# A ring of expert weights that overlays the trunk's memory: 24 places and two used once, seven loads issued one at a time

### What does this kernel compute?

```
x = x + tanh(g_xattn[0]) * attention0(layernorm(x), ctx)     # 16 heads of 32
x = x + tanh(g_ffn[0])   * quantised_ffn(layernorm(x))       # ternary weights, inner 2048
x = x + tanh(g_xattn[1]) * attention1(layernorm(x), ctx)     # a temperature per head, from a small MLP
# the mixture (its input is normalised too)
affinity = softmax(x @ gate_w.T)                             # 8 experts
gating, idx = top_k(affinity.T, 24)
h   = silu(x[idx] @ w_gate[e].T) * (x[idx] @ w_up[e].T)      # inner 2048, per expert
y_e = h @ w_down[e].T
x = x + tanh(g_ffn[1]) * scatter_add(gating * y_e at idx)
```

### What was edited?

The trunk's tensors are laid out by the time at which they die, so that four more blocks of the ring (20 to 23) and two blocks used once lie over the second attention's tensors. The first two pieces of the mixture (0 and 1) go to the blocks used once; the ring holds pieces 2 to 25. All 26 are issued within the trunk, each as soon as the tensors under it are dead: after the split of the tops (`parts_ready`), after the last scores (`turned_mm`), after the last weighing (`pv_mm`), after the output projection (`y_mm`). Seven loads (k from 13 to 19) each wait until the load before them has landed. The load of `gate_w` moves into the trunk. In the mixture, some small tensors take other places, the scatter matrices are made three pairs later, and the matmuls that only keep TensorE busy at its start go from 18 to 6.

```diff
-OWN, AFTER_FIRST, AFTER_VALUES, AFTER_FFN, AFTER_SECOND, AT_TOP = range(0, 7), range(7, 10), range(10, 15), range(15, 20), range(20, 22), range(22, 24)
+OWN, AFTER_FIRST, AFTER_VALUES, AFTER_FFN = range(0, 7), range(7, 10), range(10, 15), range(15, 20)
...
-MOE_SLOTS = [6, 0, 1, *AFTER_FIRST, 4, 3, *AFTER_FFN, *AFTER_VALUES, 5, 2, *AFTER_SECOND, *AT_TOP]
-NSLOT, TRUNK_PIECES = len(MOE_SLOTS), 19
+MOE_SLOTS = [6, 0, 1, *AFTER_FIRST, 4, 3, *AFTER_FFN, *AFTER_VALUES, 5, 20, 21, 22, 23, 2]
+NSLOT, TRUNK_SLOTS, ONCE = len(MOE_SLOTS), 19, 2
...
-                def expert_pieces(first, last, own_slots=True):
+                def expert_pieces(first, last, own_slots=True, one_by_one=False):
                     for k in range(first, last):
                         if own_slots:
                             sp.wait_ge(*released[HOLDER[MOE_SLOTS[k]]])
-                        S.load_expert_piece(sp, k)
+                        if one_by_one:
+                            sp.wait_ge(*S.expert_piece_in(k + ONCE - 1))
+                        S.load_expert_piece(sp, k + ONCE)
...
                 sp.wait_ge(kv_mm, NUNITS)
-                expert_pieces(13, 18, own_slots=False)
-                expert_pieces(18, TRUNK_PIECES)
+                expert_pieces(13, 18, own_slots=False, one_by_one=True)
+                expert_pieces(18, TRUNK_SLOTS, one_by_one=True)
+
+                sp.wait_ge(T1.parts_ready, 2)
+                expert_pieces(19, 20, own_slots=False, one_by_one=True)
+                sp.wait_ge(T1.turned_mm, DC * ROUNDS)
+                S.load_expert_piece(sp, 0)
+                expert_pieces(20, 21, own_slots=False)
+                sp.wait_ge(T1.pv_mm, DC * ROUNDS)
+                S.load_expert_piece(sp, 1)
+                expert_pieces(21, 22, own_slots=False)
+                sp.wait_ge(T1.y_mm, 1)
+                sp.wait_ge(Q.bias_added, 2)
+                expert_pieces(22, NSLOT, own_slots=False)
...
             def _(sp):
-                sp.dma_start(gwT[:].rearrange("p c e -> p (c e)"), A["gate_w"]).then_inc(gw_in, 16)
-                for n in range(TRUNK_PIECES, NSLOT):
-                    S.load_expert_piece(sp, n)
-                for n in range(NSLOT, NPIECES - 1):
+                for n in range(NSLOT + ONCE, NPIECES - 1):
                     sp.wait_ge(w_used, n - NSLOT + 1)
                     S.load_expert_piece(sp, n)
...
-                keep_busy(nc, S, ob, 18)
+                keep_busy(nc, S, ob, 6)
                 pe.wait_ge(xs_ready, 1)
...
-                        if (matrix, p) == ("up", 0):
+                        if (matrix, p) == ("up", SCATTER_AT):
                             scatter_rows()
...
         def expert_place(n):
-            return S.ring[MOE_SLOTS[n % NSLOT]]
+            return S.once[n] if n < ONCE else S.ring[MOE_SLOTS[(n - ONCE) % NSLOT]]
```

More of the change, by code:

```diff
@@ L441, in _ @@
                 sp.dma_start(S.bias_o[1][:], A["bo"][1].broadcast_to([P, D])).then_inc(bias_o_in, 16)
+                sp.dma_start(S.gwT[:].rearrange("p c e -> p (c e)"), A["gate_w"]).then_inc(S.gw_in, 16)
                 load("wo", 1)
@@ L1076, in mixture_stage @@
         sb, ps, sem = S.late, m.ps, m.sem
[L1077 to L1089, removed]
+        HT, SCATTER_AT = 2 * DOWN_LAG, 3
+        parts = S.once[0].rearrange("p (n b) -> p n b", n=4)
+        y_parts = S.once[1][:, 0:2 * D].rearrange("p (n d) -> p n d", n=2)
+        gated = S.once[1][:, 2 * D:2 * D + NE * 4 * ST].rearrange("p (e a s) -> p e a s", e=NE, a=4)
+        xe = S.xe[:].rearrange("p (c e s) -> p c e s", c=DC, e=NE)
+        xs = S.xs[:]
+        hT = S.xs[:].rearrange("p (n t s) -> p n t s", n=HT, t=4)
+        scatter = S.scatter[:].rearrange("p (e q) -> p e q", e=NE)
+        xT = S.scatter[:, 0:DC * NQ].rearrange("p (c q) -> p c q", c=DC)
+        upto, work, maskT = S.scatter[:, 4 * NQ:5 * NQ], S.scatter[0:NE, 5 * NQ:6 * NQ], S.scatter[0:NE, 6 * NQ:7 * NQ]
+        gwT, gw_in = S.gwT, S.gw_in
         exps, neg_top, total, aff = sb("exps", [P, NE]), sb("neg_top", [P, 1]), sb("total", [P, 1]), sb("aff", [P, NE])
@@ L1092, in mixture_stage @@
         mask, rank, slot = sb("mask", [P, NE]), sb("rank", [P, NE]), sb("slot", [P, CAP])
-        hot = sb("hot", [P, NE, CAP])
-        scatter = keys[:, 4 * BANK:4 * BANK + NE * NQ].rearrange("p (e q) -> p e q", e=NE)
+        hot = S.late_end("hot", [P, NE, CAP])
         both = sb("both", [P, ST])
@@ L1100, in mixture_stage @@
         y_banks = (yb, rb)
-        gw_in, xs_ready, xT_mm, xT_ready, logit_mm, top_ready, exp_done, aff_ready, affT_mm, mask_ready, mask_mm, mask_out, rank_mm, hot_ready, gated_ready, gather_mm, scat_mm, scat_out, dve_own, pool_own = (
-            sem(n) for n in ("gw_in", "xs_ready", "xT_mm", "xT_ready", "logit_mm", "top_ready", "exp_done", "aff_ready", "affT_mm", "mask_ready", "mask_mm",
+        xs_ready, xT_mm, xT_ready, logit_mm, top_ready, exp_done, aff_ready, affT_mm, mask_ready, mask_mm, mask_out, rank_mm, hot_ready, gated_ready, gather_mm, scat_mm, scat_out, dve_own, pool_own = (
+            sem(n) for n in ("xs_ready", "xT_mm", "xT_ready", "logit_mm", "top_ready", "exp_done", "aff_ready", "affT_mm", "mask_ready", "mask_mm",
                              "mask_out", "rank_mm", "hot_ready", "gated_ready", "gather_mm", "scat_mm", "scat_out", "dve_own", "pool_own"))
@@ L1139, in _ @@
                                allow_small_or_imprecise_dtypes=True).then_inc(pool_own, 1)
-                nc.gpsimd.memset(gated, 0.0).then_inc(zeros_done, 1)
                 nc.gpsimd.memset(xe[:, :, :, CAP:ST], 0.0).then_inc(zeros_done, 1)
-                nc.gpsimd.memset(hT[:, :, :, CAP:ST], 0.0).then_inc(zeros_done, 1)
                 nc.gpsimd.tensor_tensor(both[:], S.ident[:, 0:ST], S.ident[:, ST:2 * ST], ALU.add).then_inc(pool_own, 1)
@@ L1147, in _ @@
                     nc.gpsimd.tensor_tensor(both[:], both[:], S.ident[:, k * ST:(k + 1) * ST], ALU.add).then_inc(pool_own, 1)
+                pool.wait_ge(gather_mm, 2)
+                nc.gpsimd.memset(hT[:, :, :, CAP:ST], 0.0).then_inc(zeros_done, 1)
+                pool.wait_ge(w_used, 2)
+                nc.gpsimd.memset(gated, 0.0).then_inc(zeros_done, 1)
             @block.tensor
             def _(pe):
-                keep_busy(nc, S, ob, 18)
+                keep_busy(nc, S, ob, 6)
                 pe.wait_ge(xs_ready, 1)
@@ L1183, in scatter_rows @@
                     for e in range(NE):
-                        last = nc.tensor.transpose(fb[:, e // 4, (e % 4) * NQ:(e % 4 + 1) * NQ], gated[0:NQ, e].rearrange("q a s -> q (a s)"), S.ident[0:NQ, 0:NQ])
+                        last = nc.tensor.transpose((ob, rb)[e // 4][:, (e % 4) * NQ:(e % 4 + 1) * NQ], gated[0:NQ, e].rearrange("q a s -> q (a s)"), S.ident[0:NQ, 0:NQ])
                     last.then_inc(scat_mm, 1)
@@ L1220, in down @@
                     e, k = p // PAIRS, p % PAIRS
+                    if n == AT["down", 0]:
+                        pe.wait_ge(zeros_done, 2)
+                    if k == 0 and e == 1:
+                        pe.wait_ge(scat_out, 2)
                     if k == 0 and e >= 2:
@@ L1254, in _ @@
                 pe.wait_ge(xe_up, 1)
-                pe.wait_ge(zeros_done, 3)
+                pe.wait_ge(zeros_done, 1)
                 for n, (matrix, p) in enumerate(ORDER):
@@ L1268, in _ @@
                             if p == 1:
-                                pe.wait_ge(scat_out, 1)
                                 pe.wait_ge(pool_own, 6)
@@ L1292, in _, with scattered_out @@
                 nc.scalar.copy(xe[:, 0:2, :, 0:CAP], gu[:, 0, 0:2 * NE * CAP].rearrange("p (c e s) -> p c e s", c=2, e=NE)).then_inc(xe_low, 1)
-                act.wait_ge(scat_mm, 1)
-                nc.scalar.copy(scatter.rearrange("s (h e) q -> s h (e q)", h=2), fb[:, :, 0:4 * NQ]).then_inc(scat_out, 1)
+                def scattered_out():
+                    act.wait_ge(scat_mm, 1)
+                    for half, bank in enumerate((ob, rb)):
+                        nc.scalar.copy(scatter.rearrange("s (h e) q -> s h (e q)", h=2)[:, half, :], bank[:, 0:4 * NQ]).then_inc(scat_out, 1)
                 def silu(p):
@@ L1311, in _ @@
                         silu(p - 1)
+                    if (matrix, p) == ("gate", SCATTER_AT + 1):
+                        scattered_out()
                     if matrix == "down" and p == NPAIRS - LAST_DOWNS:
@@ L1348, in _, with choice @@
                 nc.vector.tensor_copy(xe[:, 2:4, :, 0:CAP], gu[:, 1, 0:2 * NE * CAP].rearrange("p (c e s) -> p c e s", c=2, e=NE)).then_inc(xe_up, 1)
[L1349 to L1353, removed]
+                def choice():
+                    dve.wait_ge(hot_ready, 1)
+                    dve.wait_ge(zeros_done, 3)
+                    for k in range(4):
+                        last = nc.vector.tensor_tensor(gated[0:NQ, :, k, 0:CAP], hot[0:NQ], aff[0:NQ, :].unsqueeze(2).broadcast_to([NQ, NE, CAP]), ALU.mult)
+                    last.then_inc(gated_ready, 1)
```

(52 more changed lines are left out.)

### What did one profiled run look like?

One profiled execution on the slowest core, in us unless ns is written; L12 is line 12 of the kernel. 1 busy time (PEld: TensorE's weight loads), 2 busy tenths in 40 slices (PEclk: granted clock), 3 DMA queues, 4 the chain that ended last, 5 costly groups with the idle time before them and its releaser, 6 DMA issues.

```text
span 448.2 us, 7684 instructions; the slowest of 8 cores (443.7 to 448.2 us)
## 1 busy us (share of the span) xinstructions
PE 340.4 (76%) x3266; PEld 183.0 (41%) x3266; DVE 179.6 (40%) x325; ACT 135.2 (30%) x218; POOL 7.9 (2%) x30
## 2 busy tenths in 40 slices
PE   2999989989987987978999466466656657556665
PEld 2997667876655556745333111111111111111121
DVE  2536897677849941235544211212111121111221
ACT  3556656796747843422111000000000000000000
POOL 2000000010010000020000000000000000000000
PEclk9989999999997588999999965955866765785686
DMA  7998454557999269129999999999999999999992
GB/s 186 289 343 292 134 192 149 194 203 259 303 336 334 96 204 322 44 72 322 330 330 342 337 344 351 336 341 336 334 330 349 335 345 341 341 330 344 344 331 80
DMA packets 20475, 124.69 MB, mean 278 GB/s; under 512 B 3110, under 2 KB 4470, under 8 KB 5850
## 3 DMA queue, kind: packets, MB, share of 16 engines
q1 hardware_dynamic: 20442, 124.20, 82.3%
HBM read 123.99 MB, written 0.20 MB: 277 GB/s over the span
## 4 chain that ended last, share of the span: by engine, by line
DMA 44%; PE 9%; DVE 1%; issue 0%; ACT 0%
DMA ring<-in_moe_down 22%; DMA ring<-in_moe_up 15%; DMA ring<-in_moe_gate 8%; PE moe_gu L1192 4%; PE moe_ob L135 1%; PE moe_yb L1192 1%; PE moe_fb L1215 1%; PE moe_rb L1192 1%; PE moe_fb L1275 0%; PE moe_rb L1242 0%; PE moe_gu L1242 0%; PE moe_gu L1176 0%; PE moe_ob L1251 0%; DVE KT L1337 0%; PE moe_yb L1161 0%
## 5 line engine op out<-in xcount | busy, mean ns | idle before, releaser
L1192 PE MATMUL moe_gu<-ring,V 128*32 128x512 f32 x512 | 88.7, 773 | 41.3 <-DMA ring<-in_moe_gate 24.1
L1359 DVE STREAM_TRANSPOSE KT<-moe_gu 128x512 f32<-128x512 f32 x32 | 22.9, 717 | 118.3 <-PE moe_gu L1192 118.3
L1300 ACT ACTIVATE sg<-moe_fb 128x96 f32<-128x96 f32 x32 | 8.0, 250 | 178.6 <-PE moe_fb L1215 178.6
L1192 PEld LDWEIGHTS moe_gu<-ring,V 128*32 128x32 f32 x512 | 14.1, 122 | 80.4 <-issue 63.2
L1365 DVE STREAM_TRANSPOSE KT<-moe_gu 128x512 f32<-128x512 f32 x32 | 22.9, 717 | 50.7 <-PE moe_gu L1192 50.6
L503 PE MATMUL trunk_big<-w,ctxT 128*128 128x512 f32 (+1 forms) x144 | 40.0, 426 | 0.1
L1192 PE MATMUL moe_yb<-ring,hT 128*32 128x512 f32 x128 | 22.0, 762 | 18.9 <-DMA ring<-in_moe_down 18.9
L503 PEld LDWEIGHTS trunk_big<-w,ctxT 128*128 128x128 f32 (+1 forms) x144 | 26.7, 193 | 11.1 <-issue 4.5
L1215 PEld LDWEIGHTS moe_fb<-KT,both 128*32 128x32 f32 x512 | 18.0, 136 | 27.3 <-issue 25.6
L1192 PE MATMUL moe_rb<-ring,hT 128*32 128x512 f32 x96 | 17.4, 801 | 12.4 <-DMA ring<-in_moe_down 12.4
L260 ACT ACTIVATE work<-trunk_big 128x1200 f32<-128x1200 f32 x16 | 18.7, 1171 | 26.0 <-PE trunk_big L252 26.0
(11 more groups left out here) (207 smaller groups left out, 430.6 us busy)
## 6 DMA issues: line engine op xcount, KB each, us to landing
ring<-in_moe_gate SPq DMA_DIRECT2D x32, 1024.0 KB, 32.4
ring<-in_moe_up SPq DMA_DIRECT2D x32, 1024.0 KB, 32.7
ring<-in_moe_down SPq DMA_DIRECT2D x31, 1024.0 KB, 33.0
ring<-in_ffn SPq DMA_DIRECT2D x12, 1024.0 KB, 8.1
ring<-in_kv SPq DMA_DIRECT2D x3, 1024.0 KB, 13.4
ring<-in_wq SPq DMA_DIRECT2D x2, 1024.0 KB, 11.7
ring<-in_wo SPq DMA_DIRECT2D x2, 1024.0 KB, 13.1
ring<-in_ctx SPq DMA_DIRECT2D x4, 361.0 KB, 8.2
```

What stands on the lines that cost most here:

```text
L1192: last = nc.tensor.matmul(bank[t * ST:(t + 1) * ST, :], operand(t), w[:, t * BANK:(t + 1) * BANK], start=start, stop=stop)
L1359: nc.vector.transpose(parts[:, 2 * (p % 2), :], gu[:, 2 * p % 3, :]).then_inc(gate_out, 1)
```

### What were the times without the change?

| | |
|---|---|
| median of 3 executions | 451.94 us (451.05 to 463.44) |
| the profiled execution, its time | 450.06 us |
| its span on the slowest core | 448.2 us (cores 443.7 to 448.2) |
| PE / DVE / ACT busy | 76% / 40% / 30% of the span |
| moved by DMA | 124.69 MB, mean 278 GB/s |
| chain that ended last | DMA 44%, PE 9% of the span |

### What was expected?

Expert-weight loads at 340 GB/s were taken to bound the kernel from the mixture's start to its end. Starting the last 77 pieces at 191 instead of 199 us gave 451.9 - 8 = 444 us, range 440 to 448.5.

### Did it help?

Faster: a run takes 1.3% less time than it did.

The changed kernel took 445.1 us (median of 4, 444.56 to 446.09) beside 451.5 us for the kernel before (median of 4): ratio 0.9871, 95% interval 0.9843 to 0.9900. That is 5.8 us less by the ratio. One of the four executions of the kernel before took 463.4 us in a slower state that this chip shows at times; it is left out of the ratio. The forecast was 444 us, 8 less.

The account below looks back on a forecast made before the run.

Parts of the forecast that it names:

- The bound: From the mixture's start to its end, loads of expert weights bind: DMA engines always busy at 340 GB/s, TensorE 61%.
- The price of a lone load: Before the unbroken run: 3.1 us transfer plus 2 us start and landing; six take 31 us, the seventh issued at 189.5.
- a gain of 8 us in the start of the run: Before the mixture: the last 77 pieces run on from about 191 us instead of 199, shrinking the DMA hole by 8 us.
- Fewer keep-busy matmuls, the late scatter and a calmer trunk pull the first use earlier, which only guards this gain: At the mixture's start: these three changes bring the first use of a piece earlier, protecting the 8 us without adding to it.
- the third refill 2 us behind the first: In the mixture: before, the first use released a load at 211.57 us, and the third was to come 2 us later.

### Why was the forecast right, and where a step of it was not?

The forecast was 444 us, the measured time 445.1 us, 5.8 us less than before by the ratio. The main cause of the gain is the new layout of the memory, which lets seven more loads start before the mixture stage does. In the kernel before, the ring was full from 163 us on and the next expert load was issued at 197 us, among the mixture's first instructions; the DMA engines, on which everything from there to the end depends at 340 GB/s, moved 57 and 48 GB/s from 179 to 201 us. In the changed kernel the unbroken run of the last 77 loads begins 5.5 us earlier (on the mean of the 8 cores, called the mean core below; counted from the end of the keys and values) and the span ends 5.0 us earlier. With the layout but no load waiting for the landing of another the ratio was 0.9887, that of the whole change beside it (0.9884, 5.2 us). With the waits and the old layout it was only 0.9972 (1.3 us), with the cut to 6 keep-busy matmuls and the old layout 0.9982 (0.8 us, within noise of nothing). Waits and cut together in the old layout were not tried; if they add, they come to 2.1 us of the 5.2.

**The bound was read rightly.** The forecast took the loads as the bound from the mixture's start to its end, and the gain as the part that is filled of the time in which the DMA engines stood nearly idle before it. The late stretch kept its rate (340 and 336 GB/s), and from the start of the run to the end of the span it was 251.1 us on the mean core before and 251.6 after.

**The price of a lone load was too low.** Six loads follow the keys and values before the run of the last 77; in the changed kernel each of them has to land before the next is issued. The forecast put one at 5.1 us and six at 31 us. On the slowest core they took 4.9 to 7.1 us, 5.6 on average, so the seventh was issued at 192.3 us instead of 189.5; on the mean core 5.3 us, six in 31.9. Forecast was a gain of 8 us in the start of the run, and 5.5 us came on the mean core (5.0 from slowest core to slowest core). Of the 2.5 us between, 0.9 is this price. About 1 us is that the forecast started from the slowest core of the kernel before, where the run began 38.4 us after the first load and not 37.4 as on the mean core, and 0.5 us was rounded away. The Trainium skill (SBUF — State Buffer, The DMA setup-cost knee) fits a transfer as 2 us, mostly the confirmation of the last byte, and data at 436 GB/s, and calls the fit an approximation. By that page the estimate for 1.049 MB is 4.4 us. The trace is above it on every one of these loads, with eight cores loading at once.

**"Fewer keep-busy matmuls, the late scatter and a calmer trunk pull the first use earlier, which only guards this gain": this came out in part.** What counts in the changed kernel is the third used piece, since with all 26 places full no load can go on before it. It came 1.1 us earlier on the mean core (54.3 us after the end of the keys and values instead of 55.4). From the mixture's start to it there were 2.5 us less (15.8 instead of 18.3), but the mixture began 1.4 us later (38.5 instead of 37.1), and this the forecast did not foresee. The attention ended 1.6 us sooner, yet the barrier waits for the load queue, which on the slowest core issued the last of its seven loads 4.1 us after the first of them: there the mixture began 6.4 us after the attention's end, in the kernel before 1.5 us after it. The cut does guard the gain, and the gain needs it: the third use comes just when the seven loads are through. Putting the 18 matmuls back into the changed kernel cost 2.1 us (0.9931 against 0.9884) and left the DMA engines at a share of 0.49 from 212 to 220 us; taking 12 of them from the kernel before moved it by 0.2% (0.9982, interval 0.9961 to 1.0003). So the cut of these matmuls has about two fifths of the gain (2.1 of 5.2 us in that batch), but only on top of the layout. The late scatter was not tried by itself; with 6 keep-busy matmuls the old kernel takes 16.1 us from the mixture's start to the third use, the changed one 15.8 and 16.1 in its two profiles, so on this stretch the rest of the change has brought 0.3 us at most. And the forecast had the third refill 2 us behind the first; in the kernel before it is 2.7 us behind (214.27 and 211.57 us).

**The waits do not add to the layout.** Letting each of the seven loads wait for the landing of the one before spares the attention (33.0 us against 36.8 without the waits, mean core), but the late last issue takes it back at the barrier, where 5.4 us pass instead of 1.7. Both ways the mixture begins 38.5 us after the keys and values. In the old layout, where the queue is through its six issues before the attention ends, the barrier takes 1.5 us as ever and the waits bring 1.3 us.

**Why it was not more.** Two bounds meet, the landing of the loads and the first uses. Letting five of the loads be issued by the mixture, so that the barrier does not wait for the queue, brought the third use 2.2 us forward and the end only 1.1 us on the mean core (ratio 0.9867 against 0.9884, intervals that overlap). Dropping the waits so that the loads are early brought nothing either. To gain more, both have to come forward at once, loads that land sooner and a mixture that begins sooner; that was not tried, nor was the new layout with 18 matmuls and without the waits, so what the layout earns with nothing else is not measured alone.

### What carries over to other kernels?

When a stage is bound by loads, look for the stretch before it in which the DMA engines are idle and ask what would let loads start there; but add up the places too, because a full ring stops them until places come free, and work ahead of the first uses that cost nothing before can then come on the path (here 12 matmuls, 2.1 us). A queue that issues loads late in a stage holds the barrier at its end for all engines. Compare its last issue with the last arithmetic, and think of letting the next stage issue what need not be early (here that brought the next stage 2.3 us forward on the mean core, and the end by 1 us or less). Loads one at a time spare the engines beside them, but their price has to be taken from lone loads of that size on a busy chip.

### What did the runs show of the hardware?

- A 1 MB load alone on its core, with the other seven cores loading too, took 4.9 to 7.1 us from issue to the next issue on the slowest core (5.3 on the mean core), against 3.1 us for each in an unbroken run (1.049 MB at 340 GB/s).
- Under a burst of 1 MB loads TensorE stood still 1.2 to 2.8 us at a time on each of the 8 cores of the kernel before, with no semaphore wait that the profile shows. Each time an instruction block of 16 KB had come in 1.3 to 1.6 us before it went on. With single loads four to six of the eight cores were free of that.
- After 8 us without a matmul the granted TensorE clock was 0.50, and 18 keep-busy matmuls took 7.05 us instead of 4.37.
- The first three of the loads issued in a row took 0.33 to 0.42 us each on the queue, the fourth 1.73 us; the fourth load of expert weights in the row that the mixture issued in the kernel before likewise 1.77 us. Of the six issued in a row from 158.70 us on in the kernel before it was the second (1.90 us).
